# A chunked recurrence on Trainium2: the carried states and one scale split move from GpSimd to VectorE, and VectorE's waits are put in another order

## The chip, the cores and the metric

The kernel runs on one core of a Trainium2 chip. TensorE (PE) multiplies matrices into PSUM, VectorE (DVE) and GpSimd (POOL) work element by element, ScalarE (ACT) applies functions and copies, and SyncE (SP) issues the DMAs. The engines run their own programs and meet at semaphores. The metric is the device time in microseconds (us) of one execution; lower is better.

## The reference

One layer over 2,048 tokens of width 128: a layer norm, a mixer, a residual, and then a small feed-forward part with its own norm and residual. The mixer is a recurrence with two coupled states z and s for each of 32 heads with 32 state rows and 8 columns:

```python
S = 1.0 / (1.0 + dt*k + (dt*dt) * A)
z = S * (z - dt * A * s + dt * (Bz * u))
s = s + dt * z + dt * (Bx * u)
y = Cz @ z + Cx @ s                       # per head, per token
out = ((y + skip * value) * silu(gate)) @ W_out.T
```

`value` is a short causal convolution of a projection with silu, u is `value` by heads, dt and k come from a further projection, and the rows Bz, Bx, Cz, Cx are a product of `value` with `W_bc`, each divided by its norm over the 32 state rows.

## The kernel before

The 2,048 tokens are cut into 8 blocks of 256, and each block into 8 chunks of 32 steps (CH = 8, L = 32). Inside a chunk the recurrence of the coefficients is solved for all heads and chunks at once, in both directions from the middle; outputs of a chunk are then triangular products on TensorE, plus the state carried into the chunk. Block 0 and block 7 are written out, blocks 1 to 6 are a loop; work of a block overlaps that of its neighbours. Each engine's program is an order written by hand.

A block goes through these steps, with the names of the code:

- `d_rows` (TensorE), `d_copy` (ScalarE, L763) and `running_products` (VectorE, L1115) make running products of the denominators; `products_turned` and `inverse_products` (ScalarE, L774 to L783) lay them out as `pd` and make the inverse `pi` by Ln and Exp.
- `coefficients` (VectorE, L1125 to L1135) makes `alpha` ("shears", 8 instructions, L1125), corrects `pi` by a Newton step (L1129, L1131) and makes `bt`.
- `recursion` (VectorE): M = 16 steps k, and in each four pairs of instructions (L1157 a product, L1161 a sum, each once for each half of the groups), all with both inputs in SBUF. Into it, ahead of a step k, other work is hooked: `turn_values` (L1167), `row_scales` (L1176, L1178: the reciprocals of the norms), `mask_scores` part 2 (L1233) of the block before, and `gated` (L1242, L1245) of the block before.
- `split_scales`: the reciprocal rows are split into three bf16 parts, by GpSimd (L1010 to L1020) and with copies on ScalarE (L851), and spread over partitions by TensorE (`scale`, L479). There are two halves of heads, hence two splits a block.
- `operands` (VectorE, L1186), once for each half, forms the operands from the products, the scales and the recursion's result; GpSimd adds `sheared` and `added`. `mask_scores` parts 0 and 1 are hooked into it.
- `product` and `sums` (TensorE, L443, L459) and `rows_out` (ScalarE, L818, L828) make the products with `W_bc` and their norms, 8 units for each half. `scores` (L543), `outputs_local` (L557) and `outputs_state` (L565, L566) make the outputs.
- `links` (GpSimd, L1055 to L1068) makes the factors that carry a state over a chunk, `across` and `to_end`. `states` (GpSimd, L1030 to L1045) then carries the state through the 8 chunks of the block before: 44 small instructions, in a chain. `spread_states` on ScalarE (L882) copies four chunk states at a time for `outputs_state`.

GpSimd's program for a block is: `states` of the block before, the first split, `links`, `sheared`, the second split, `added`, `sheared`, `added`. After the last block its `states` run once more.

Of the kernel before, what the change touches and what calls it, by code (L numbers as in the profile page):

```python
# [56 lines left out]
def mixer_kernel(nc, a):  # L57
    with ExitStack() as ctx:
# [58 lines left out]
        part = sb("part", [P, 2, 2, G, CH])  # L117
# [17 lines left out]
        st_t, st_z, st_s = (st_all[:, i].rearrange("p (k g d) -> p k g d", k=2, g=G) for i in range(3))  # L135
# [7 lines left out]
        VD = E[:, 1, 1, 0:HU // 2]  # L143

# [123 lines left out]
        RT = 4  # L268

# [104 lines left out]
        def _(pe):  # L374
# [19 lines left out]
            def d_rows(b, gh):  # L394
# [6 lines left out]
                else:  # L401
                    pe.wait_ge(d_out, 2 * b + 1)
                for g4 in range(4):
                    g = 4 * gh + g4
                    mm = pe.matmul(ps[:, 6 + g4 // 2, TB * (g4 % 2):TB * (g4 % 2) + TB],
                                   coef[:, P * g:P * g + P], x4[:, :], start=True, stop=True)
# [208 lines left out]
            def second_half(b, before, after):  # L615
# [26 lines left out]
                if after:  # L642
                    product(b + 1, 0, 3)
                scores(b, 0, 3)
# [3 lines left out]
                scale(b, 7)  # L648
# [49 lines left out]
            value(0, 5)  # L698
            d_rows(0, 0)
# [58 lines left out]
        def _(act):  # L758
            def d_copy(b, gh):
# [3 lines left out]
                act.activation(d_rows_of[:, HG * gh:HG * gh + HG, 1:].rearrange("p (g c) l -> p g l c", c=CH),  # L763
                               over_time(psf[:, 3072:4096]), ACT.Copy).then_inc(d_out, 1)
# [105 lines left out]
            def inputs_moved(b, gh):  # L870
                act.wait_ge(kin_mm, 2 * b + gh + 1)
                act.wait_ge(st_ready, 18 * b + 1)
# [3 lines left out]
            def spread_states(b, c):  # L876
                act.wait_ge(st_ready, 18 * b + 2 * c + 9)
# [72 lines left out]
            value(0, 5)  # L950
            d_copy(0, 0)
# [32 lines left out]
        def _(pool):  # L984
# [18 lines left out]
            def split_scales(b, part):  # L1003

                own = rt[0:64, :]
                n = 10 * b + 5 * part
                if part or not isinstance(b, int) or b:
                    pool.wait_ge(rt3_ready, 8 * b + 4 * part)
                pool.wait_ge(rt_step, RT * b + 2 * part + 2)
# [6 lines left out]
                if not isinstance(b, int) or b:  # L1016
                    pool.wait_ge(r_mm, 8 * b + 4 * part - 4)
                for k in range(2):
                    rows = slice(NH * k, NH * k + NH)
                    pool.tensor_tensor(rt3[2 * NH:3 * NH, part, k, :], rt[rows, :], rt_mid[rows, :],  # L1020
                                       ALU.subtract).then_inc(split, 1)
                pool.wait_ge(split, n + 5)

            def states(b):

                pool.wait_ge(st_ready, 18 * b + 1)
                pool.wait_ge(psi_ready, 10 * b + 10)
                for i in range(2):
                    m = across[:, i, :, :, 0].unsqueeze(3).broadcast_to([P, 2, G, DH])
                    pool.tensor_tensor(part[:, i], carry[:, :], m, ALU.mult).then_inc(st_step, 1)  # L1030
                for i, src in enumerate((part[:, 0], part[:, 1])):
# [430 lines left out]
```

## Time and profile before

| | |
|---|---|
| three runs | 1010.97, 1014.93, 1016.95 us; median 1014.93 |
| the profiled execution | 1017.04 us, span of its instructions 1015.2 us |
| busy share of the span | TensorE matmul 71%, VectorE 81%, ScalarE 44%, GpSimd 44% |
| chain that ended last, shares | VectorE 32%, TensorE 27%, issue 22%, ScalarE 8%, GpSimd 6% |
| mean granted TensorE clock | 0.83 of full speed |

A busy share is a mean over stages with different limits, so the stages have to be read one by one. The chain is followed back from the last instruction to whatever released each step; "issue" is time in which the engine waited for nothing that the profile shows. In a timeline, a row with x2 holds two instructions, its time is from the start of the first to the end of the last, and the bracket at its end tells how long the engine stood idle before the row and what released it.

### The profile page before, as it was taken

Reading aid. Unit: us, or ns where it says so; the run is one execution under the profiler, and the core shown is the slowest. Engines: PE = TensorE matmul, PEld = TensorE weight load, DVE = VectorE, ACT = ScalarE, POOL = GpSimd, SP = SyncE. Lnnn points to the kernel's source line nnn. Section 1 sums busy time; section 2 is a strip of 40 time slices with the busy share of each in tenths; the row PEclk is TensorE's granted clock in tenths of the full one; section 3 lists DMA queues with packets and bytes.
Section 4 is the critical chain, followed back from the end, with each engine's and each line's share of the span. In section 5 each row is a group of like instructions: output and inputs, shape, how many; then the busy total and the mean of one; then the engine's idle time right before and its main releaser. Section 6 shows DMA issues by size and latency. Waiting matters only on the chain.

```text
span 1015.2 us, 38883 instructions
## 1 busy us (share of the span) xinstructions
PE 722.9 (71%) x16816; PEld 548.3 (54%) x16816; DVE 822.4 (81%) x1630; ACT 448.7 (44%) x613; POOL 445.4 (44%) x581
## 2 busy tenths in 40 slices
PE   3249557877678768786877777875887788735488
PEld 2236345656456556565656555654665566524456
DVE  5744986899968997899789987899689979996632
ACT  2174343726273536345453636453733545430232
POOL 3000663284435643374329442654437433943700
PEclk9578877999689978789779968997978978965589
DMA  5102200220021102210112002110211011010001
GB/s 188 47 18 88 91 0 26 68 67 28 6 89 47 44 7 74 65 46 6 44 51 68 27 24 71 47 44 7 91 47 46 6 45 43 5 30 3 4 3 42
DMA packets 19112, 44.52 MB, mean 44 GB/s; under 512 B 3072, under 2 KB 9360, under 8 KB 18800
## 3 DMA queue, kind: packets, MB, share of 16 engines
q1 hardware_dynamic: 18928, 41.82, 13.2%
q8 instruction: 146, 2.39, 1.0%
q14 instruction: 38, 0.31, 0.1%
HBM read 39.13 MB, written 2.49 MB: 41 GB/s over the span
## 4 chain that ended last, share of the span: by engine, by line
DVE 32%; PE 27%; issue 22%; ACT 8%; POOL 6%; DMA 0%; DVEq 0%; ACTq 0%; POOLq 0%
DVE ZS L1161 11%; PE ps L443 10%; DVE rec_t L1157 6%; DVE ps L1186 6%; PE ps L543 5%; PE ps L459 3%; ACT pd L774 3%; POOL rt_hi L1010 2%; POOL C L1000 2%; PE ps L520 2%; DVE AB L1186 2%; DVE E L1227 2%; PE ps L744 1%; ACT AB L776 1%; PE ps L733 1%
## 5 line engine op out<-in xcount | busy, mean ns | idle before, releaser
L443 PE MATMUL ps<-V,w_ring 128*128 128x256 f32 x1024 | 286.6, 434 | 44.6 <-ACT raw L828 19.1
L443 PEld LDWEIGHTS ps<-V,w_ring 128*128 128x128 f32 x1024 | 212.6, 216 | 93.7 <-issue 38.7
L818 ACT ACTIVATE sq<-ps 128x512 f32<-128x512 f32 x128 | 75.9, 596 | 185.7 <-PE ps L443 185.3
L1161 DVE TENSOR_TENSOR ZS<-ZS,rec_t 128x128 f32<-128x128 f32 x512 | 149.9, 331 | 0.0
L1157 DVE TENSOR_TENSOR rec_t<-AB,ZS 128x128 f32<-128x128 f32 x512 | 148.4, 328 | 0.3
L543 PE MATMUL ps<-C,raw 32*32 32x32 f32 x8192 | 101.6, 208 | 50.7 <-issue 36.2
L1000 POOL TENSOR_TENSOR C<-AB,raw 128x1024 f32<-128x1024 f32 x32 | 75.5, 2385 | 132.2 <-DVE AB L1186 132.2
L543 PEld LDWEIGHTS ps<-C,raw 32*32 32x32 f32 x8192 | 92.1, 120 | 71.8 <-issue 71.8
L1037 POOL TENSOR_TENSOR st_all<-hist,kin 128x128 f32<-128x128 f32 x64 | 70.2, 1097 | 110.3 <-ACT kin L873 105.9
L459 PE MATMUL ps<-sq,band 128*32 128x256 f32 x512 | 78.5, 434 | 27.3 <-ACT sq L818 27.3
L828 ACT ACTIVATE raw<-ps 128x512 f32<-128x512 f32 x128 | 75.2, 593 | 33.5 <-PE ps L543 31.0
L479 PE MATMUL ps<-rt,sel 96*128 96x256 bf16 x256 | 45.9, 318 | 60.0 <-ACT rt L851 24.7
L1186 DVE TENSOR_TENSOR ps<-raw,ps 128x1024 f32<-128x1024 f32 x64 | 78.0, 1220 | 11.6 <-PE ps L479 11.6
L989 POOL TENSOR_TENSOR raw<-AB,E 128x1024 f32<-128x1024 f32 x16 | 38.0, 2378 | 105.4 <-DVE AB L1186 105.4
L1186 DVE TENSOR_TENSOR AB<-ps,ZS 128x1024 f32<-128x1024 f32 x64 | 75.4, 1220 | 1.1
L882 ACT ACTIVATE vb<-hist 32x512 f32<-32x512 f32 x64 | 40.2, 628 | 74.9 <-PE ps L566 52.6
L1233 DVE TENSOR_TENSOR E<-ps,causal 128x512 f32<-128x512 f32 (+1 forms) x24 | 20.7, 864 | 59.3 <-PE ps L543 59.1
L479 PEld LDWEIGHTS ps<-rt,sel 96*128 96x128 bf16 x256 | 24.6, 109 | 81.8 <-ACT rt L851 20.6
L1010 POOL TENSOR_TENSOR rt_hi<-rt,one 64x256 bf16<-64x256 f32 x16 | 29.1, 1816 | 87.8 <-DVE rt L1178 87.8
L459 PEld LDWEIGHTS ps<-sq,band 128*32 128x32 f32 x512 | 26.7, 120 | 65.9 <-ACT sq L818 32.5
L1042 POOL TENSOR_TENSOR st_all<-st_all,across 128x128 f32<-128x128 f32 x112 | 57.6, 533 | 4.4
L566 PE MATMUL ps<-C,vb 128*32 128x32 f32 x1024 | 27.6, 205 | 31.3 <-issue 31.3
(158 smaller groups left out, 1319.8 us busy)
## 6 DMA issues: line engine op xcount, KB each, us to landing
w_ring<-in_w_bc SPq DMA_DIRECT2D x64, 512.0 KB, 3.6
x_scratch<-raw SPq DMA_DIRECT2D x1, 1024.0 KB, 3.9
xt<-in_x SPq DMA_DIRECT2D x8, 128.0 KB, 2.1
out_y<-C SPq DMA_DIRECT2D x4, 256.0 KB, 2.3
x<-x_scratch SPq DMA_DIRECT2D x7, 128.0 KB, 3.4
coef<-in_sel SPq DMA_DIRECT2D x1, 512.0 KB, 5.1
w_conv<-in_conv_w SPq DMA_DIRECT2D x1, 512.0 KB, 4.4
w_ring<-in_w SPq DMA_DIRECT2D x2, 256.0 KB, 3.1
```

The costliest lines, as they stand in the source:

```text
L443: mm = pe.matmul(ps[:, 6 + u % 2, TB * i:TB * i + TB], weights[:, half, P * g4:P * g4 + P], V[:, half, :], start=(half == 0), stop=(half = ...
L459: mm = pe.matmul(ps[32 * (q % 2):32 * (q % 2) + 32, 4, 0:TB], band[:, col:col + 32], sq[:, u % 3, TB * i:TB * i + TB], start=(m == 0 and i ...
L479: mm = pe.matmul(slot(k % 2)[:, TB * g4:TB * g4 + TB], sel3[:, col:col + P], rt3[:, gh, q % 2, :], start=True, stop=True)
L543: mm = pe.matmul(ps[rows, bank, L * (k % 16):L * (k % 16) + L], EF[comp][rows, gc, :], C_rows[rows, comp, gc // CH, gc % CH, :], start=(co ...
L818: act.activation(sq[:, u % 3, :], ps[:, 6 + u % 2, :], ACT.Square).then_inc(sq_ready, 1)
L828: act.activation(raw[:, q, gh, 512 * pair:512 * pair + 512], ps[:, 6 + u % 2, :], ACT.Copy).then_inc(raw_ready, 1)
L1000: pool.tensor_tensor(by_chunk_rows(C[:, comp, gh]), over_time(part), over_time(raw[:, 3 - comp, gh]), ALU.add).then_inc(ec_pool, 1)
L1037: pool.tensor_tensor(st_t[:, :], st[c][:, :], kin[:, c], ALU.add).then_inc(st_step, 1)
L1042: pool.tensor_tensor(dst[:, :], st_t[:, :], m, ALU.mult).then_inc(st_step, 1)
L1157: dve.tensor_tensor(rec_t[:, gh], m, two_ways(ZS, *src, r), ALU.mult).then_inc(rec_m, 1)
L1161: dve.tensor_tensor(two_ways(ZS, *new, r), two_ways(ZS, *old, r), rec_t[:, gh], op).then_inc(rec_a, 1)
L1186: dve.tensor_tensor(out, x, y, ALU.mult).then_inc(ec, 1)
```

## The change

Four things change. (1) `states` leaves GpSimd; VectorE does it in 26 wider instructions (`state_step` 0 to 25), one ahead of and one behind each pair of sums in the recursion, beginning at the recursion's pair number 14 (`ST_FIRST`); for the last block they stand behind the layer norm. (2) The first half's split goes to VectorE (`split_first`); the second half's stays on GpSimd. (3) In the recursion the hooks stand at other steps: `row_scales` at k = 2, `split_first` at 3, `turn_values` at 5; in block 0 at 13, 14 and 15. `coefficients` of blocks 1 to 7 does the Newton step before the shears, `mask_scores` part 1 moves behind two further steps of `operands`, and on TensorE `scale(b, 7)` goes ahead of the last scores. (4) In the prologue the second `d_rows` gets PSUM banks 4 and 5 and goes ahead of `value(0)`.

```diff
 # TensorE, second_half
+                scale(b, 7)
                 scores(b, 0, 3)
                 if after:
                     product(b + 1, 0, 4)
                     sums(b + 1, 0, 1)
-                scale(b, 7)
 # TensorE, prologue (ScalarE alike)
-            value(0, 5)
-            d_rows(0, 0)
+            d_rows(0, 0, 4)
+            pe.wait_ge(d_out, 1)
+            value(0)
 # ScalarE
-                act.wait_ge(st_ready, 18 * b + 2 * c + 9)
+                act.wait_ge(st_ready, 9 * b + c + 5)
 # GpSimd
             def operand_sums(b):
-                split_scales(b, 0)
                 links(b)
                 sheared(b, 0)
-                split_scales(b, 1)
+                split_scales(b)
...
             with pool.Fori(1, NB) as b:
-                states(b - 1)
                 operand_sums(b)
-            states(NB - 1)
 # VectorE, recursion
+                        if states and ST_FIRST <= n < ST_FIRST + 26:
+                            state_step(b - 1, n - ST_FIRST)
                         for gh in range(2):
                             r = slice(HG * gh, HG * gh + HG)
                             dve.wait_ge(rec_m, REC * b + n + gh + 1)
...
+                        if states and ST_FIRST <= n + 1 < ST_FIRST + 26:
+                            state_step(b - 1, n + 1 - ST_FIRST)
+            def state_carried(b):
+                dve.wait_ge(st_ready, 9 * b + 1)
+                dve.wait_ge(psi_ready, 10 * b + 10)
+                dve.tensor_tensor(part[:, :, :].rearrange("p i k g d -> p i (k g) d"), carry_rows.unsqueeze(1).broadcast_to([P, 2, 2 * G, DH]),
+                                links_of(across, 0), ALU.mult).then_inc(st_step, 1)
+            def state_entered(b, c):
+                if c == 0:
+                    dve.wait_ge(kin_ready, 2 * b + 2)
+                dve.wait_ge(st_ready, 9 * b + c + 2)
+                dve.tensor_tensor(st_t, st[c][:, :].rearrange("p k g d -> p (k g) d"),
+                                kin[:, c].rearrange("p k g d -> p (k g) d"), ALU.add).then_inc(st_step, 1)
+            def state_linked(b, c):
+                dve.wait_ge(st_step, 17 * b + 2 * c + 2)
+                dve.tensor_tensor(st_zs.rearrange("p i k g d -> p i (k g) d"), st_t.unsqueeze(1).broadcast_to([P, 2, 2 * G, DH]),
+                                links_of(across, c + 1) if c + 1 < CH else links_of(to_end, CH), ALU.mult).then_inc(st_step, 1)
+            def state_moved(b, c):
+                dve.wait_ge(st_step, 17 * b + 2 * c + 3)
+                dve.tensor_tensor(st[c + 1][:, :], st_zs[:, :, 0], st_zs[:, :, 1], ALU.add).then_inc(st_ready, 1)
...
+            def split_first(b):
...
+                dve.tensor_copy(rt_hi[0:64, :], own).then_inc(split, 1)
+                dve.wait_ge(split, n + 1)
+                dve.tensor_tensor(own, own, rt_hi[0:64, :], ALU.subtract).then_inc(split, 1)
+                dve.wait_ge(split, n + 2)
+                dve.tensor_copy(rt_mid[0:64, :], own).then_inc(split, 1)
+                dve.wait_ge(split, n + 3)
+                for k in range(2):
+                    rows = slice(NH * k, NH * k + NH)
+                    dve.tensor_tensor(rt3[2 * NH:3 * NH, 0, k, :], rt[rows, :], rt_mid[rows, :],
+                                      ALU.subtract).then_inc(split, 1)
 # VectorE, block_steps
-                hooks = {2: turn_values, 4: lambda b: row_scales(b, 0)}
+                hooks = {2: lambda b: row_scales(b, 0), 3: split_first, 5: turn_values} if before else {13: lambda b: row_scales(b, 0), 14: split_first, 15: turn_values}
...
-                operands(b, 1, after_e=lambda: after_e(1), after_t=lambda: mask_scores(b, 1))
+                operands(b, 1, after_e=lambda: after_e(1), after_scale=lambda: mask_scores(b, 1))
 # VectorE, behind the last block
             layernorm(0, EARLY, 0, 0)
+            for n in range(26):
+                state_step(NB - 1, n)
             mask_scores(NB - 1, 2)
```

In `coefficients` the eight shears become a function `shears()`, called behind the Newton step where `inverse_first` is set.

## Rows read from the trace of the kernel before

**Rows 1.** Timeline of VectorE, block 0 and what precedes it (start us, us, engine, line, what)

```profile
59.45 4.56 DVE L1115 TENSOR_TENSOR_SCAN AB<-AB,one 128x2112 f32<-128x2112 f32 x1 [5.42 <-ACT AB L763]
...
102.93 1.06 DVE L1167 TENSOR_TENSOR E<-V,ps 128x512 f32<-128x512 f32 x1 [16.13 <-PE ps L424]
...
109.84 0.42 DVE L1157 TENSOR_TENSOR rec_t<-AB,ZS 128x128 f32<-128x128 f32 x2
...
128.77 0.48 DVE L1161 TENSOR_TENSOR ZS<-ZS,rec_t 128x128 f32<-128x128 f32 x2
...
133.77 1.23 DVE L1186 TENSOR_TENSOR ps<-raw,ps 128x1024 f32<-128x1024 f32 x1 [4.28 <-PE ps L479]
```

**Rows 2.** Timeline of GpSimd in block 0

```profile
110.09 19.63 POOL L1010 TENSOR_TENSOR rt_hi<-rt,one 64x256 bf16<-64x256 f32 x1 [87.80 <-DVE rt L1178]
```

**Rows 3.** Timeline of ScalarE, same stretch

```profile
51.71 2.02 ACT L763 ACTIVATE AB<-ps 128x1024 f32<-128x1024 f32 x1 [4.62 <-issue]
...
115.00 2.42 ACT L861 ACTIVATE ub<-ps 32x512 f32<-32x512 f32 x4
...
131.18 0.85 ACT L851 ACTIVATE rt<-rt_mid 32x256 bf16<-32x256 bf16 x2 [0.57 <-POOL rt_mid L1014]
```

**Rows 4.** Timeline of VectorE, one loop block (x2: pair of instructions)

```profile
393.82 0.69 DVE L1233 TENSOR_TENSOR E<-ps,causal 128x512 f32<-128x512 f32 x1 [6.35 <-PE ps L543]
...
407.45 3.23 DVE L1125 SCALAR_TENSOR_TENSOR AB<-ps,a_ch,pd 128x256 f32<-128x256 f32 x8 [1.55 <-POOL C L1000]
...
417.63 0.49 DVE L1157 TENSOR_TENSOR rec_t<-AB,ZS 128x128 f32<-128x128 f32 x2
...
424.01 1.04 DVE L1167 TENSOR_TENSOR E<-V,ps 128x512 f32<-128x512 f32 x1 [3.06 <-PE ps L424]
...
431.01 0.40 DVE L1176 TENSOR_SCALAR rt<-rt 64x256 f32<-64x256 f32 x1
...
433.11 0.54 DVE L1157 TENSOR_TENSOR rec_t<-AB,ZS 128x128 f32<-128x128 f32 x2
...
439.93 1.22 DVE L1233 TENSOR_TENSOR E<-ps,causal 128x1024 f32<-128x1024 f32 x1 [0.21 <-PE ps L543]
...
457.69 0.68 DVE L1242 TENSOR_TENSOR YG<-SV,ps 128x512 f32<-128x512 f32 x1
...
460.84 1.23 DVE L1186 TENSOR_TENSOR ps<-raw,ps 128x1024 f32<-128x1024 f32 x1
```

**Rows 5.** Timeline of GpSimd, the same loop block

```profile
433.58 6.45 POOL L1037 TENSOR_TENSOR st_all<-hist,kin 128x128 f32<-128x128 f32 x1
```

**Rows 6.** Timeline of ScalarE, the same loop block

```profile
401.33 1.28 ACT L783 ACT_TABLE_LOAD   x1 [0.83 <-DVE ps L1186]
402.62 4.00 ACT L783 ACTIVATE pi<-AB 128x2112 f32<-128x2112 f32 x1
...
431.37 2.58 ACT L882 ACTIVATE vb<-hist 32x512 f32<-32x512 f32 x4 [2.29 <-POOL hist L1045]
```

**Rows 7.** Timeline of TensorE, the same loop block

```profile
411.95 6.62 PE L443 MATMUL ps<-V,w_ring 128*128 128x256 f32 x16 [1.98 <-issue]
...
456.01 0.20 PE L566 MATMUL ps<-C,vb 128*32 128x32 f32 x1
```

**Rows 8.** Timeline of VectorE, block 7's recursion

```profile
853.06 2.35 DVE L1135 TENSOR_TENSOR AB<-ps,pi 128x1024 f32<-128x1024 f32 x2
...
895.32 1.23 DVE L1186 TENSOR_TENSOR ps<-raw,ps 128x1024 f32<-128x1024 f32 x1
```

**Rows 9.** Timeline of VectorE, last operand steps and what follows

```profile
934.30 0.69 DVE L1233 TENSOR_TENSOR E<-ps,causal 128x512 f32<-128x512 f32 x1 [3.21 <-PE ps L543]
...
952.74 5.58 DVE L1373 TENSOR_SCALAR ZS<-xn_pad,ln_mv,ln_rstd 128x128 f32<-128x128 f32 x14
964.45 1.22 DVE L1233 TENSOR_TENSOR E<-ps,causal 128x1024 f32<-128x1024 f32 x1 [6.12 <-PE ps L543]
```

**Rows 10.** Timeline of TensorE after block 7

```profile
967.48 1.26 PE L557 MATMUL ps<-E,ub 128*32 128x32 f32 x126
```

More of the change, by code:

```diff
@@ L134, in mixer_kernel @@
         raw_flat = raw[:, :, :, :].rearrange("p q h u -> p q (h u)")
-        st_t, st_z, st_s = (st_all[:, i].rearrange("p (k g d) -> p k g d", k=2, g=G) for i in range(3))
+        st_t = st_all[:, 0].rearrange("p (a d) -> p a d", d=DH)
+        st_zs = st_all[:, 1:3].rearrange("p i (k g d) -> p i k g d", k=2, g=G)
+        carry_rows = carry[:, :].rearrange("p k g d -> p (k g) d")
         st = [hist[:, c] for c in range(CH)] + [carry]
@@ L392, in gate, with d_rows @@
                 mm.then_inc(gate_mm, 1)
-            def d_rows(b, gh):
+            def d_rows(b, gh, bank=6):
                 if gh == 1:
@@ L400, in d_rows @@
                         pe.wait_ge(v_ready, 2 * b + 2)
-                else:
+                elif bank == 6:
                     pe.wait_ge(d_out, 2 * b + 1)
@@ L758, in _, with d_copy @@
         def _(act):
-            def d_copy(b, gh):
+            def d_copy(b, gh, bank=6):
                 act.wait_ge(d_mm, 2 * b + 2 - gh)
@@ L949, in _ @@
             d_copy(0, 1)
-            value(0, 5)
-            d_copy(0, 0)
+            d_copy(0, 0, 4)
+            value(0)
             act.wait_ge(x4_stored, 64)
@@ L1132, in coefficients, with recursion @@
                                          op0=ALU.subtract, op1=ALU.mult, reverse0=True).then_inc(newton, 1)
+                if inverse_first:
+                    shears()
                 dve.wait_ge(newton, 2 * b + 2)
                 for gh in range(2):
+                    dve.wait_ge(dt_mm, 2 * b + 1 + gh)
                     dve.tensor_tensor(steps(bt, gh, 1), over_time(slot(gh)), steps(pi, gh, 1),
                                       ALU.mult).then_inc(coef_used, 1)
-            def recursion(b, between):
+            def recursion(b, between, states):
                 dve.wait_ge(coef_used, 10 * b + 10)
@@ L1178, in row_scales @@
                 dve.reciprocal(own, own).then_inc(rt_step, 1)
+            def split_first(b):
+                own = rt[0:64, :]
+                n = 10 * b
+                if not isinstance(b, int) or b:
+                    dve.wait_ge(rt3_ready, 8 * b)
+                    dve.wait_ge(r_mm, 8 * b - 4)
+                dve.wait_ge(rt_step, RT * b + 2)
+                dve.tensor_copy(rt_hi[0:64, :], own).then_inc(split, 1)
[8 more added lines that the diff above has]
+                                      ALU.subtract).then_inc(split, 1)
             def operands(b, gh, after_e=lambda: None, after_t=lambda: None, after_scale=lambda: None):
@@ L1342, in block_steps @@
                     hooks[15] = lambda b: gated(b - 1)
-                coefficients(b)
-                recursion(b, hooks)
+                coefficients(b, before)
+                recursion(b, hooks, before)
                 dve.wait_ge(rec_a, REC * b + REC)
```

82 lines of the change are left out of this document (41 added, 41 removed).

## The prediction

> **What bounds the kernel now.** I read first the chain that ended last, then the timelines of the engines at three places: block 0, one block of the loop, and the end. No engine is full; the end is set by a chain that goes from VectorE to TensorE and ScalarE and back.
>
> In block 0 VectorE stops at 86.8 us (102.93 less the 16.13 of waiting) because `turn_values`, at k = 2, waits for TensorE's `dt_inner`, which stands behind a row of products. It resumes, and then runs 48 pairs of two-SBUF-input instructions without a gap: from 109.84 to 128.77 there are 47 steps of 0.403 us [rows 1]. GpSimd's first scale split begins at 110.09 inside that stretch and takes 19.63 us, to 129.72: it ends half a microsecond after VectorE's last pair (128.77 + 0.48) [rows 1, 2]. Only then can ScalarE copy the split (its last copy ends at 132.03), TensorE spread it, and VectorE begin `operands` at 133.77 [rows 1, 3]. ScalarE was done with everything else ahead of those copies at 117.42 [rows 3].
>
> In the loop block shown the recursion lasts from 417.63 to 460.84, 43.2 us [rows 4]. Worked out: 64 pairs at 0.403 are 25.8; `turn_values` waits 3.06 for TensorE and works 1.75 (1.04, and a 512-wide transpose taken like the 0.68 of `gated`); `row_scales` 2.1 (431.01 to 433.11); `mask_scores` 0.21 + 1.22; `gated` two of 0.68. That is 35.5, and 7.7 us are left: the recursion's pairs slowed by GpSimd's `states`, which run beside them. GpSimd pays too: one 128x128 addition lasts 6.45 us, from 433.58 to 440.03, and ends when VectorE pauses for the mask [rows 4, 5].
>
> Behind the recursion stands a second chain of almost the same length. ScalarE's Exp for `pi` starts 401.33 and ends 406.62; the last products follow it on ScalarE, then TensorE's second half of products at 411.95, the scores of the block before (they release `mask_scores` at 439.93), and `outputs_state`, which ends at 456.2 [rows 4, 6, 7]. `gated` at 457.69 is 1.5 us behind that: a VectorE that were faster here could gain only this much before it waits [rows 4, 7].
>
> **The change, step by step.** *Prologue.* `d_rows(0, 0)` gets banks of its own and goes ahead of `value(0)`. ScalarE's first `d_copy` ends at 53.73 and takes 2.02; the second can follow it, to 55.75, so the running products, which waited for it, start 3.7 us before 59.45 [rows 1, 3]. `value` moves behind, but its products' rows queue on ScalarE behind `pi` anyway. All of block 0 moves by -3.7.
>
> *Block 0's recursion.* The hooks move to k = 13 to 15, so there is no stop: from 83.1 (86.8 - 3.7) the 56 pairs left take 22.6, `row_scales` 2.1, `split_first` 2.1 (below), `turn_values` 1.75: done at 111.7. The products on ScalarE end no later than 113.7 (115.00 + 2.42 - 3.7), its four split copies take four times about 0.43, to 115.5, and TensorE and VectorE follow 1.74 later as before (132.03 to 133.77): `operands` at 117.2 in place of 133.77, **-16.6 us** [rows 1, 3].
>
> *States on VectorE.* Twenty-six instructions in place of GpSimd's 44. Seventeen are 128 wide; in an unslowed stretch one of that width costs 0.20 (half of 0.403). Nine are 256 wide, which no like row shows: 512 wide stands at 0.68, less the 0.08 by which neighbours overlap (a pair's 0.48 against its step of 0.40), 0.60; a third of the way from 0.20 to 0.60 is 0.335. Sum 17 x 0.20 + 9 x 0.335 = 6.4. Each stands between two pairs of the recursion, so I take its latency as hidden; exposed it would be 0.31 and 0.45, sum 9.3; at 0.20 for all, 5.2. `split_first`: two copies near 0.43 (the 64x256 TENSOR_SCALAR's 0.40) and three subtractions near 0.42 (0.335 + 0.08), one behind the other: 2.1, between 1.6 and 2.3 [rows 4]. VectorE's recursion is then 25.8 + 6.4 + 2.1 + 2.1 + 1.75 + 1.2 + 1.35 = 40.7. The slowing goes, since GpSimd has nothing left to do from `added` to `links`.
>
> *Order behind the recursion.* `scale(b, 7)` goes ahead of the last scores, and `mask_scores(b, 1)` behind the steps that used to queue behind its 6.35 us of waiting [rows 4]. VectorE would be done with `operands` some 4.7 earlier, but `coefficients` now takes `pi` first, and Exp on ScalarE waits for VectorE only the last 0.83 before 401.33 [rows 6]; with scale 7's half microsecond of TensorE out of the way of product 5, Exp starts 1.0 earlier, `pi` is there at 405.6. From there the same 10.2 us (407.45 to 417.63) lead to the recursion: it starts at 415.8, **-1.8** [rows 4, 6].
>
> *Loop blocks 2 to 6.* VectorE alone would end at 415.8 + 40.7 = 456.5. TensorE's chain, 1.0 earlier, ends at 455.2, and `gated` (1.35) and the last four pairs (1.6) follow: 458.2. The chain decides: 460.84 - 458.2 = **-2.6 a block, -13.0 for five** [rows 4, 7]. `turn_values`, at k = 5 now, comes at about 429, behind TensorE, so its 3.06 is not paid again.
>
> *Blocks 1 and 7.* Here `turn_values` did not wait and the old recursion took 39.9 (855.41 to 895.32), under my 40.7 [rows 8]: -1.8 + 0.8 = -1.0 each, **-2.0**.
>
> *The end.* The reordering brings block 7's `operands` 3.2 forward, the wait ahead of its second mask. But the last block's `states` ran beside layernorm on GpSimd; now they follow it on VectorE, one behind the other, 9.3 us: layernorm's last scaling ends 958.32 - 3.2 = 955.1, states 964.4, mask 965.6, about where it ended before (965.67). TensorE had started `outputs_local` only at 967.48, behind transposes that move forward too; it starts now at 965.6: **-1.9** [rows 9, 10].
>
> The moved split of the second half and `links` cost nothing: GpSimd is idle there; without that cover they are what they are now.
>
> Sum: -16.6 - 13.0 - 2.0 - 1.9 = -33.5 on the profiled execution's 1017.04 (1.8 of it lies outside the span): 983.5. That execution is 2.1 above the median of the runs, so I forecast **981**.
>
> A rule of the Trainium skill speaks against the largest term. *SBUF — State Buffer*, Who interferes with whom: a VectorE instruction with two SBUF inputs contends with a GpSimd one that reads SBUF, and whichever issues first holds the shared pair for its whole instruction. By that, GpSimd would wait for one VectorE instruction, not for 48 pairs, so the 19.63 would be something of the instruction itself (third rival). Without the rule the third rival is still told by its row.
>
> **Rivals.** *1. Exposed latency (0.17).* The state steps cost 9.3 and not 6.4. For: they are one dependent chain. Against: each has a pair between itself and the next. Blocks 1 and 7 lose 2.9 each; in the loop VectorE ends at 459.4, 1.2 behind the chain: 5.8 + 6.0 = 11.8, giving 993.
>
> *2. VectorE sets the loop (0.12).* TensorE's chain shortens more than ScalarE's 1.0, for instance because the 1.98 of issue and the 6.62 for 16 products at 411.95 shrink [rows 7]. Then a block ends at 456.5, 1.7 earlier: 5 x 1.7 = 8.5, giving 973.
>
> *3. The 19.63 belongs to the first use (0.04).* The first split on GpSimd is now block 0's second, with TensorE's scales of the second half behind it; about 15 of the 16.6 would be lost again there: 996. Against: the row ends with VectorE's last pair, and 6.45 us of a plain addition end likewise.
>
> *4. Slower (0.05).* ScalarE waits in its queue for the fourth carried state (`spread_states`). It came at 431.37 [rows 6]; on VectorE I get step 10 at 434.7: 415.8 + 25 pairs (10.1) + the three hooks (5.95) + 11 steps (2.75). Behind the 2.6 of spreading stands one square (0.6), due before the last scores release the next copy at 438.9: slack 1.0. Beyond it every microsecond is lost in each of seven blocks. The gain of 33.5 is gone when that state is 5.7 later still (33.5/7 + 1.0), half a microsecond more for each of the 11 steps; at 0.6 more, 6.6 late, 7 x 5.6 = 39 is lost, 1021. Against: no row shows such a price.
>
> **Chances.** The forecast's own case has 0.62 and spans 976 to 990. The range takes in rivals 1 and 2 and the lower costs: 969 to 996. A measurement can tell about 0.5% here, 5 us. Faster 0.95 (the first case and rivals 1 to 3), and rival 4, where its price stops short, same 0.02, and else slower 0.03.
>
> **What would show it.** The changed profile should have: no GpSimd instruction over 3 us; block 0's `operands` near 117; pairs of the recursion at 0.40 with the states between them, 128-wide at 0.20; a VectorE wait for TensorE before `gated` of 1 to 2 us in the loop and none at `turn_values`; `pi` about 1 us earlier against the end of the recursion before it; 26 state instructions behind layernorm. It is wrong if the state steps stand idle between pairs, if a GpSimd split in block 0 still takes 15 us or more, or if ScalarE's spreading holds up the products.

## The result and the profile after

The changed kernel takes 981.65 us (median of 4 runs, 978.96 to 984.93) against 1014.76 us (4 runs, 1010.97 to 1016.95): ratio 0.968, 95% interval 0.964 to 0.972. The forecast was 981 (969 to 996). That the total agrees so closely is partly luck: the terms below it miss in both directions. All medians here are of runs in the chip's faster state, so one run of `vectore_all_three` in the slower one, 975.49, is left out of its median.

The page of the changed kernel, busy time and instructions of each engine, then the chain that ended last:

```profile
PE 713.6 (73%) x16816; PEld 542.6 (56%) x16816; DVE 835.0 (85%) x1878; ACT 447.3 (46%) x613; POOL 210.1 (22%) x189
...
DVE 31%; PE 29%; issue 19%; ACT 13%; POOL 2%; DVEq 0%; ACTq 0%; DMA 0%; POOLq 0%
```

Still no engine is full and the chain still goes round VectorE, TensorE and ScalarE. Where the time came from is read by setting the starts of `operands` of the eight blocks side by side, in the two profiled executions (spans 1015.2 and 977.2):

| step | start of `operands` before → after | forecast | measured |
|---|---|---|---|
| to block 0 | 133.77 → 116.08 | -16.6 | -17.7 |
| block 1 | 241.90 → 226.76 | -1.0 | +2.6 |
| blocks 2 to 6 | block 6: 789.17 → 755.78 | -13.0 | -18.3 |
| block 7 | 895.32 → 859.70 | -1.0 | -2.2 |
| end of span | 1015.2 → 977.2 | -1.9 | -2.4 |
| sum | | -33.5 | -38.0 |

The two profiled executions took 1017.04 and 978.96, the one 2.3 above its median and the other 2.7 below. So some 5 of the 38.0 lie between executions and not in the change, and a term that misses by a few microseconds here is not clear of that. Two other kernels below keep the loop of before; over blocks 2 to 6 they took 546.3 and 545.5, where the profile of before has 547.3.

VectorE's timeline after, the lines that answer to [rows 1, 4, 9]: block 0, the loop block whose recursion starts at 395.14, and the end.

```profile
55.71 4.56 DVE L1097 TENSOR_TENSOR_SCAN AB<-AB,one 128x2112 f32<-128x2112 f32 x1 [1.33 <-ACT AB L771]
...
107.91 1.05 DVE L1202 TENSOR_TENSOR E<-V,ps 128x512 f32<-128x512 f32 x1
...
116.08 1.23 DVE L1240 TENSOR_TENSOR ps<-raw,ps 128x1024 f32<-128x1024 f32 x1 [4.55 <-PE ps L486]
...
385.09 2.29 DVE L1116 TENSOR_TENSOR AB<-pd,pi 128x2048 f32<-128x2048 f32 x1 [4.48 <-ACT pi L791]
...
389.62 3.22 DVE L1108 SCALAR_TENSOR_TENSOR AB<-ps,a_ch,pd 128x256 f32<-128x256 f32 x8
...
395.14 0.49 DVE L1147 TENSOR_TENSOR rec_t<-AB,ZS 128x128 f32<-128x128 f32 x2
...
413.56 0.29 DVE L1183 TENSOR_TENSOR hist<-st_all 128x128 f32<-128x128 f32 x1
...
434.52 0.69 DVE L1296 TENSOR_TENSOR YG<-SV,ps 128x512 f32<-128x512 f32 x1 [1.70 <-PE ps L573]
...
437.86 1.23 DVE L1240 TENSOR_TENSOR ps<-raw,ps 128x1024 f32<-128x1024 f32 x1
...
917.96 0.42 DVE L1162 TENSOR_TENSOR part<-carry,across 128x256 f32<-128x256 f32 x1
...
927.60 1.22 DVE L1287 TENSOR_TENSOR E<-ps,causal 128x1024 f32<-128x1024 f32 x1
```

In block 0 `turn_values` (107.91) waits for nothing, and `operands` starts at 116.08. In the loop VectorE stands idle for 4.48 us ahead of Newton's first instruction (385.09), waiting for `pi`, with the shears queued behind; the fourth carried state is written at 413.56 + 0.29, 18.7 us behind the recursion's start; `gated` waits 1.70 for TensorE. GpSimd's first scale split, now the second half's, answers to [rows 2]:

```profile
128.15 0.60 POOL L1017 TENSOR_TENSOR rt_hi<-rt,one 64x256 bf16<-64x256 f32 x1
```

It takes 0.60 us where the one of before took 19.63. ScalarE in the same loop block answers to [rows 6]:

```profile
381.14 3.85 ACT L791 ACTIVATE pi<-AB 128x2112 f32<-128x2112 f32 x1
...
405.61 0.59 ACT L836 ACTIVATE raw<-ps 128x512 f32<-128x512 f32 x1
413.97 2.58 ACT L890 ACTIVATE vb<-hist 32x512 f32<-32x512 f32 x4 [7.77 <-DVE hist L1183]
416.57 0.60 ACT L826 ACTIVATE sq<-ps 128x512 f32<-128x512 f32 x1
417.07 0.59 ACT L836 ACTIVATE raw<-ps 128x512 f32<-128x512 f32 x1
```

ScalarE stands still for 7.77 us, from 406.2 to 413.97, because `spread_states` heads its queue and waits for VectorE's fourth state; the square and the copy behind it wait too. TensorE after, with product n for unit n of a half's eight (L450): product 2 of the next block's first half, the last scores, and product 6 of the second half in three blocks:

```profile
204.62 3.78 PE L450 MATMUL ps<-V,w_ring 128*128 128x256 f32 x8 [6.24 <-ACT raw L836]
...
314.07 1.99 PE L450 MATMUL ps<-V,w_ring 128*128 128x256 f32 x8 [0.69 <-ACT raw L836]
...
364.50 1.99 PE L450 MATMUL ps<-V,w_ring 128*128 128x256 f32 x8
...
413.87 1.46 PE L550 MATMUL ps<-C,raw 32*32 32x32 f32 x128
417.71 3.49 PE L450 MATMUL ps<-V,w_ring 128*128 128x256 f32 x8 [2.39 <-ACT raw L836]
```

Product 6 waits for the copy at 417.07. The same eight matmuls take 1.99 us or up to 3.78. The windows of the rows at 204.62 and 314.07 give the granted clock (the third number from the end, ahead of the DMA share): 0.50, that is 1.2 GHz, and 1.00, 2.4 GHz.

```profile
204.62:208.40 3.78, 3.78 (x10) 2.59 (x12) 3.78 (x15) 0.92 (x2) 0.00 (x0) 0.50 0.00 0
314.07:316.06 1.99, 1.99 (x10) 1.50 (x12) 1.99 (x8) 0.93 (x2) 0.00 (x0) 1.00 0.00 0
```

In this profile product 6 took 3.47 to 3.78 us in the four loop blocks where TensorE had stood 1.49 to 6.24 us for the copy, and 1.99 in the two where it had stood 0.69 and 0.84. So a wait there was mostly paid for twice. It is not a rule: behind waits of 1.41 to 1.83 ahead of product 0 the same execution shows 1.97 to 1.99, and `shears_first` below has 1.99 behind a wait of 1.62 at product 6.

### The profile page after: what moved, and what is told of

It reads as the page before. It is cut to its first block, busy times and chain, and to the rows that moved or that the text cites. A ratio compares the mean times of both kernels' runs of the same rounds, so it can differ in the third digit from the quotient of the medians.

```text
span 977.2 us, 38669 instructions
## 1 busy us (share of the span) xinstructions
PE 713.6 (73%) x16816; PEld 542.6 (56%) x16816; DVE 835.0 (85%) x1878; ACT 447.3 (46%) x613; POOL 210.1 (22%) x189
## 3 DMA queue, kind: packets, MB, share of 16 engines
q8 instruction: 146, 2.39, 1.0%
## 4 chain that ended last, share of the span: by engine, by line
DVE 31%; PE 29%; issue 19%; ACT 13%; POOL 2%; DVEq 0%; ACTq 0%; DMA 0%; POOLq 0%
PE ps L450 11%; DVE ps L1240 6%; DVE ZS L1153 4%; PE ps L550 4%; ACT pd L782 3%; DVE rec_t L1147 3%; PE ps L466 3%; ACT pi L791 3%; DVE AB L1240 2%; DVE E L1281 2%; DVE AB L1108 2%; PE ps L387 2%; ACT AB L784 2%; PE ps L752 1%; ACT raw L836 1%
## 5 line engine op out<-in xcount | busy, mean ns | idle before, releaser
L450 PE MATMUL ps<-V,w_ring 128*128 128x256 f32 x1024 | 279.9, 426 | 52.7 <-ACT raw L836 28.9
L450 PEld LDWEIGHTS ps<-V,w_ring 128*128 128x128 f32 x1024 | 208.0, 211 | 104.3 <-issue 41.4
L1153 DVE TENSOR_TENSOR ZS<-ZS,rec_t 128x128 f32<-128x128 f32 x512 | 129.5, 302 | 1.1
L1147 DVE TENSOR_TENSOR rec_t<-AB,ZS 128x128 f32<-128x128 f32 x512 | 128.0, 299 | 0.5
L550 PEld LDWEIGHTS ps<-C,raw 32*32 32x32 f32 x8192 | 91.2, 119 | 66.4 <-issue 66.0
L1040 POOL TENSOR_TENSOR to_end<-ZS,pi 128x128 f32<-128x128 f32 x8 | 3.6, 456 | 483.1 <-DVE ZS L1153 483.1
L890 ACT ACTIVATE vb<-hist 32x512 f32<-32x512 f32 x64 | 40.2, 628 | 115.4 <-DVE hist L1183 66.4
L466 PE MATMUL ps<-sq,band 128*32 128x256 f32 x512 | 76.2, 423 | 20.4 <-ACT sq L826 20.3
L412 PE MATMUL ps<-x,coef 128*128 128x256 f32 x128 | 40.1, 469 | 16.9 <-ACT AB L771 12.3
L771 ACT ACTIVATE AB<-ps 128x1024 f32<-128x1024 f32 x16 | 32.2, 2014 | 40.7 <-PE ps L412 36.5
L1116 DVE TENSOR_TENSOR AB<-pd,pi 128x2048 f32<-128x2048 f32 x8 | 18.3, 2292 | 35.9 <-ACT pi L791 35.9
```

The costliest lines, as they stand in the source:

```text
L412: mm = pe.matmul(ps[:, bank + g4 // 2, TB * (g4 % 2):TB * (g4 % 2) + TB], coef[:, P * g:P * g + P], x4[:, :], start=True, stop=True)
L450: mm = pe.matmul(ps[:, 6 + u % 2, TB * i:TB * i + TB], weights[:, half, P * g4:P * g4 + P], V[:, half, :], start=(half == 0), stop=(half = ...
L466: mm = pe.matmul(ps[32 * (q % 2):32 * (q % 2) + 32, 4, 0:TB], band[:, col:col + 32], sq[:, u % 3, TB * i:TB * i + TB], start=(m == 0 and i ...
L550: mm = pe.matmul(ps[rows, bank, L * (k % 16):L * (k % 16) + L], EF[comp][rows, gc, :], C_rows[rows, comp, gc // CH, gc % CH, :], start=(co ...
L890: act.activation(vb[rows, :, :, :, DH * j:DH * j + DH].rearrange("p c k g d -> p (c k g) d"), hist[rows, c:c + 4].rearrange("p c k g d -> ...
L1147: dve.tensor_tensor(rec_t[:, gh], m, two_ways(ZS, *src, r), ALU.mult).then_inc(rec_m, 1)
```

## The experiments

Each group was timed against runs of the kernel before on the same chip; ratios are to those.

| run | edit | us | ratio, 95% interval |
|---|---|---|---|
| the change | | 981.65 | 0.968 (0.964 to 0.972) |
| b0_hooks_late | before, block 0's hooks late | 999.01 | 0.985 (0.984 to 0.987) |
| prologue_only | before, new prologue | 1010.73 | 0.996 (0.994 to 0.997) |
| states_on_gpsimd | change, states back | 967.89 | 0.953 (0.951 to 0.955) |
| st_first_10 | change, states from pair 10 | 969.57 | 0.956 (0.953 to 0.959) |
| shears_first | change, shears ahead of Newton | 964.60 | 0.951 (0.947 to 0.955) |
| both_on_gpsimd | change, states and split back | 965.30 | 0.951 (0.947 to 0.955) |
| gpsimd_states_and_shears | states back, shears first | 961.98 | 0.950 (0.948 to 0.952) |
| early_states_and_shears | pair 10, shears first | 965.43 | 0.955 (0.952 to 0.958) |
| spread_behind | change, ScalarE's queue order | 968.84 | 0.959 (0.955 to 0.962) |
| old_mask_order | change, old place of scale 7 and mask | 994.87 | 0.983 (0.978 to 0.987) |
| vectore_all_three | pair 10, shears first, spread behind | 964.24 | 0.951 (0.948 to 0.954) |
| gpsimd_all_orders | both back, shears first, spread behind | 964.51 | 0.952 (0.948 to 0.956) |

### Block 0

`b0_hooks_late`: the kernel before, both splits on GpSimd, with only this:

```diff
-                hooks = {2: turn_values, 4: lambda b: row_scales(b, 0)}
+                hooks = {2: turn_values, 4: lambda b: row_scales(b, 0)} if before else {13: lambda b: row_scales(b, 0), 15: turn_values}
```

> The kernel before, with block 0's hooks alone moved: row_scales to k = 13, turn_values to k = 15; both splits stay on GpSimd. Theory (VectorE's unbroken pairs keep GpSimd out): the first split instruction begins near 107 and ends when VectorE leaves its two-input pairs, for turn_values or at the end of the recursion, so it takes 4 to 7 us in place of 19.63; operands of block 0 begin near 121 in place of 133.8, the kernel is 12 to 13 us faster. Rival (the 19.63 belongs to the instruction's first use): it takes 19 to 20 us again, operands begin near 131, the gain is at most 3 us.

Measured: some 15 us less. Its GpSimd, then its VectorE:

```profile
107.19 3.46 POOL L1010 TENSOR_TENSOR rt_hi<-rt,one 64x256 bf16<-64x256 f32 x1 [84.72 <-DVE rt L1178]
```
```profile
110.11 1.05 DVE L1167 TENSOR_TENSOR E<-V,ps 128x512 f32<-128x512 f32 x1
...
119.36 1.23 DVE L1186 TENSOR_TENSOR ps<-raw,ps 128x1024 f32<-128x1024 f32 x1 [4.52 <-PE ps L479]
```

The same first instruction on GpSimd takes 3.46 (less than the 4 to 7 expected), not 19.63, and ends at 110.65, half a microsecond after VectorE leaves its pairs for `turn_values`. It is still the program's first split, so the 19.63 does not belong to the first use; it ends where VectorE's row of pairs ends.

`prologue_only`: the kernel before with banks 4 and 5 for `d_rows(0, 0)` and `value(0)` behind it.

```diff
 # ScalarE (TensorE alike)
-            value(0, 5)
-            d_copy(0, 0)
+            d_copy(0, 0, 4)
+            value(0)
```

> The kernel before, with only the prologue's edit: the second d_rows in banks 4 and 5 and ahead of value(0), with its copy. Theory: the running products begin at 55.7 in place of 59.45 and everything behind them moves by 3.7 us, the end too. Rival: the products with W_bc set block 0 and wait for value, which now comes later; the start of operands in block 0 stays within 1 us of 133.8.

Measured: 4.5 us less (0.3 to 0.6%), near the 3.7 forecast. In its one trace the running products start at 57.02 and `operands` at 131.39, both 2.4 sooner than before; the other kernels with this prologue start the running products between 55.11 and 56.89. GpSimd's split is untouched by it:

```profile
107.70 19.63 POOL L1011 TENSOR_TENSOR rt_hi<-rt,one 64x256 bf16<-64x256 f32 x1 [85.39 <-DVE rt L1179]
```

### Where the carried states stand

`states_on_gpsimd`: the changed kernel with `states` taken off VectorE (`state_step` and its calls removed) and put back on GpSimd, behind `added` and ahead of `links`; the rest as in the change.

```diff
...
             with pool.Fori(1, NB) as b:
+                states(b - 1)
                 operand_sums(b)
+            states(NB - 1)
...
```

> The changed kernel with the carried states back on GpSimd, all else as changed (first split on VectorE, the order of waits, the prologue). Theory A (in the loop VectorE is not the bound, and ScalarE's wait for the fourth state is on the path): the pairs are slowed again by some 7 us a block, but VectorE had slack; the fourth state comes earlier than 18.7 us after the start of the recursion, ScalarE's 7.8 us of waiting for it shrinks, and the kernel is between 966 and 985. Theory B (the slowing taken away is the gain in the loop): the recursion goes back to 43 to 48 us in each of seven blocks and the kernel is at 995 to 1010.

Measured: 0.953, below the change's 0.968 with intervals that don't meet: the moved states cost time. ScalarE and TensorE in the block that answers to the one above (its recursion starts at 394.68):

```profile
409.05 2.58 ACT L889 ACTIVATE vb<-hist 32x512 f32<-32x512 f32 x4 [3.13 <-POOL hist L1051]
```
```profile
416.05 1.99 PE L449 MATMUL ps<-V,w_ring 128*128 128x256 f32 x8 [0.69 <-ACT raw L835]
```

On GpSimd the fourth state is there 14.3 us after the recursion's start, not 18.7; ScalarE's wait is 3.13 in place of 7.77, and product 6 waits 0.69 and takes 1.99, though VectorE's pairs are slowed again, to 0.60 to 0.95 us a row of two where 0.48 is usual.

`st_first_10`: the states stay on VectorE, four pairs earlier.

```diff
-        ST_FIRST = 14
+        ST_FIRST = 10
```

> The changed kernel with the first state step at the recursion's pair 10 in place of 14, so that the steps that need kin stand where kin has just come. Theory A (ScalarE's wait for the fourth state holds back the copy that frees TensorE's bank for product 6): the fourth state comes about 2 us earlier, product 6's wait of 2.4 us falls under 1, and blocks 2 to 7 gain 1 to 2 us each: 970 to 976. Rival: what holds the loop is elsewhere on TensorE's chain: within 2 us of the changed kernel, 980 to 984.

Measured: 0.956, with an interval that meets the 0.953 of GpSimd. So it is the place of the states and not the engine that costs. Of ScalarE's 66.4 us of waiting for the fourth state (below) 54.1 remain, and product 6 waits 0.69 in all of blocks 2 to 6. The waits of the changed kernel, then of this one (total, times, longest):

```profile
ACT vb L890 <- DVE hist L1183: 66.4, 8, 12.3
...
DVE YG L1296 <- PE ps L573: 14.4, 7, 3.7
```
```profile
ACT vb L890 <- DVE hist L1183: 54.1, 8, 9.1
```

`spread_behind` leaves the states where the change put them and moves only ScalarE's wait:

```diff
-                if before:
-                    spread_states(b - 1, 0)
-                rows_out(b, 1, 4, 7)
+                rows_out(b, 1, 4, 6)
+                if before:
+                    spread_states(b - 1, 0)
+                rows_out(b, 1, 6, 7)
```

> One edit to the changed kernel, on ScalarE alone: the spreading of the carried states (which waits for the fourth state) stands behind the copies of products 4 and 5 in its queue, not ahead of them. The states stay on VectorE at pair 14. Theory A (the changed kernel loses time because ScalarE stands waiting for the fourth state, 7.8 us in block 3, with the copy behind it that TensorE's product 6 waits for): product 6 waits at most 1.0 us for its copy, as in the kernel with the shears first, and then takes 1.99 in every block, not 3.5 to 3.8 as in four of six blocks; the waits at the gate (3.7, 1.5, 1.7, 1.5, 2.9, 2.6 us in blocks 1 to 6) nearly go: 967 to 973. Theory B (the wait only moves: outputs_state then waits for the spread states, or VectorE's length is the bound): 979 to 984.

Measured: 0.959, as theory A said. Its waits, and product 6 in the block that answers to 417.71:

```profile
ACT vb L890 <- DVE hist L1184: 9.8, 2, 8.1
```
```profile
412.15 1.99 PE L450 MATMUL ps<-V,w_ring 128*128 128x256 f32 x8 [0.69 <-ACT raw L836]
```

Of 66.4 us 9.8 are left, product 6 waits 0.69 to 0.73 and takes 1.99 in each of the blocks 1 to 7, and `gated` has no wait in the block shown. Here neither the states nor any cost of VectorE moved: the queue order alone is the cause of this loss, 9 to 10 us by the ratios.

### The order ahead of the recursion

`old_mask_order`: in the changed kernel scale 7 goes behind the last scores again and the mask's second part ahead of the late steps.

```diff
-                scale(b, 7)
                 scores(b, 0, 3)
...
+                scale(b, 7)
...
-                operands(b, 1, after_e=lambda: after_e(1), after_scale=lambda: mask_scores(b, 1))
+                operands(b, 1, after_e=lambda: after_e(1), after_t=lambda: mask_scores(b, 1))
```

> One edit to the changed kernel: scale 7 goes behind the last scores and products again and the mask's second part ahead of the late steps of operands, as in the kernel before. Theory A (the prediction's: this order brings pi about 1.0 us forward in each block by letting Exp start without waiting for VectorE): pi 1 us later, the recursion too, and the fourth state behind it, 7 blocks: 987 to 995. Theory B (VectorE stands waiting 4.5 us for pi behind operands anyway, and pi's time comes from TensorE's granted clock in the products): no difference, 979 to 985. Rows that tell: the wait ahead of the mask (near 0 in the changed kernel), the time from operands to pi (47 us in block 3, by the rows of the changed kernel) and VectorE's idle stretch ahead of Newton.

Measured: 0.983 against the change's 0.968, by the ratios 15 us, about 2 a block. From the start of `operands` to the end of `pi` it is 53.2 to 57.8 us, where the change has 51.9 to 55.8 (52.2 in block 3, not the 47 that the expectation took from its rows). The waits of before are back, on VectorE and on ScalarE:

```profile
377.11 0.69 DVE L1287 TENSOR_TENSOR E<-ps,causal 128x512 f32<-128x512 f32 x1 [5.81 <-PE ps L550]
```
```profile
385.19 1.28 ACT L791 ACT_TABLE_LOAD   x1 [0.84 <-DVE ps L1240]
```

`shears_first`: in the changed kernel the shears go ahead of Newton, as before.

```diff
-                coefficients(b, before)
+                coefficients(b, False)
```

> One edit to the changed kernel: the shears go ahead of Newton's two instructions again, as in the kernel before. In the changed kernel's block 3 VectorE stands idle for 4.48 us ahead of Newton (385.09) because pi ends at 384.99, and the eight shears (3.2 us) come behind it. Theory A (the changed loop is set by the fourth carried state on VectorE, which stands at a fixed place behind the recursion's start): the shears fill the idle stretch, the recursion starts about 1.3 us earlier, the fourth state and with it ScalarE's queue too, 7 blocks x 1.3 = 9: 970 to 976. Theory B (TensorE's and ScalarE's chain from pi sets the blocks, VectorE's start does not matter): VectorE only waits longer at the gate, 980 to 984. Rows that tell: idle ahead of Newton near 1 to 2 us in place of 4.48, and ScalarE's wait for the fourth state shorter by about 1.3 a block or unchanged.

Measured: 0.951, 17 us less than the change where 9 were expected. VectorE, ScalarE and TensorE in the block that answers:

```profile
381.39 3.23 DVE L1108 SCALAR_TENSOR_TENSOR AB<-ps,a_ch,pd 128x256 f32<-128x256 f32 x8 [3.19 <-PE ps L423]
384.53 2.28 DVE L1116 TENSOR_TENSOR AB<-pd,pi 128x2048 f32<-128x2048 f32 x1
```
```profile
410.21 2.59 ACT L890 ACTIVATE vb<-hist 32x512 f32<-32x512 f32 x4 [6.39 <-DVE hist L1183]
```
```profile
413.96 1.99 PE L450 MATMUL ps<-V,w_ring 128*128 128x256 f32 x8 [0.74 <-ACT raw L836]
```

The shears fill the wait, and Newton starts with no wait for `pi`: from the end of `pi` to the recursion it is 8.9 to 9.0 us in each block where it was 10.15, close to the expected 1.3. But `pi` itself ended later behind `operands`, 4.0 in sum over the seven blocks, so that only 4.4 of the expected 9 were gained there. The larger part, 11.2 us over seven blocks, lies in the recursions. In blocks 2 to 6 product 6 stands 0.69 to 1.04 and takes 1.99: the wait of 2.39 in the block shown fell to 0.74, and with it went the second price of 1.5 us.

### Are the two moves worth anything?

`both_on_gpsimd`: states and first split back on GpSimd (`split_scales` for both halves, `split_first` gone); prologue, hooks and orders of the change stay.

```diff
-                hooks = {2: lambda b: row_scales(b, 0), 3: split_first, 5: turn_values} if before else {13: lambda b: row_scales(b, 0), 14: split_first, 15: turn_values}
+                hooks = {2: lambda b: row_scales(b, 0), 5: turn_values} if before else {13: lambda b: row_scales(b, 0), 15: turn_values}
...
+                split_scales(b, 0)
                 links(b)
```

> The changed kernel with both of its headline moves undone: states and the first half's split are on GpSimd as before; what stays is the prologue, the later hooks of block 0, the early row scales and later value turn of the loop, Newton ahead of the shears, scale 7 ahead of the last scores, the mask's later place. Theory A (the gain is that of the orders and hooks; the two moves to VectorE bring nothing by themselves): 966 to 975, that is the 967.9 of the kernel with only the states moved back, plus some 2 to 3 us in block 0, where the first split on GpSimd ended with operands at 119.4 and not at 116.1. Theory B (the split on VectorE is needed, since on GpSimd it queues behind the states and beside VectorE's pairs): operands in every block of the loop wait for the scales, 2 us or more a block, 982 or more. Rows that tell: the start of block 0's operands (119 by A), and VectorE's wait for TensorE's scale ahead of operands in the loop (near 0 by A, over 2 by B).

Measured: 965.30, 0.951. The whole gain, and more, is there without either move. (My 119 for block 0 forgot the prologue: 119.36 less some 3.9 is the 115.50 measured.) The recursion's window in the change and here, with the busy time of TensorE, its loads, VectorE, ScalarE and GpSimd in that order:

```profile
395.14:437.86 42.72, 32.94 (x1214) 25.59 (x1213) 40.45 (x167) 18.79 (x36) 0.00 (x0) 0.92 0.19 54
```
```profile
390.63:431.93 41.30, 32.65 (x1220) 25.63 (x1219) 40.26 (x137) 20.27 (x36) 24.24 (x45) 0.96 0.19 56
```

VectorE is busy 40.45 us with some 30 instructions more and GpSimd silent, and 40.26 with them on GpSimd and its own pairs slowed. What it saves in one it pays in the other.

`gpsimd_states_and_shears`: `states_on_gpsimd` with the shears first.

```diff
+                states(b - 1)
                 operand_sums(b)
...
-                coefficients(b, before)
+                coefficients(b, False)
```

> The kernel with states back on GpSimd (967.9) and the shears ahead of Newton. Theory A (with the states out of VectorE's way VectorE's start of the recursion still counts): recursion starts 1.3 us earlier in seven blocks, up to 9 us: 958 to 965. Theory B (with the states on GpSimd TensorE's chain decides the blocks, and what VectorE gains it waits at the gate): 965 to 969. Rows that tell: the start of block 7's operands, near 855 in the kernel with the states moved back, and the gate's wait in the loop (0.7 to 2.4 there; over 2 in every block by B).

Measured: 961.98, 0.950: the best measured of all, below both the kernel before and the change with intervals apart, though not apart from five others of the table. The shears bring little (0.953 to 0.950) where the states are not in the way; the time lies in theory A's range, but the two intervals meet, so it does not refute B.

`early_states_and_shears`:

```diff
-        ST_FIRST = 14
+        ST_FIRST = 10
...
-                coefficients(b, before)
+                coefficients(b, False)
```

> The changed kernel with its states on VectorE, started at pair 10 in place of 14 (that alone gave 969.6), and with the shears ahead of Newton. Theory A (the fourth state still holds ScalarE's queue, 54 us in all): it comes 1.3 us earlier in each of seven blocks, 960 to 966. Theory B (from pair 10 on TensorE decides): 967 to 971. Rows that tell: ScalarE's summed wait for the fourth state (54.1 in the kernel with pair 10), and the gate's wait.

Measured: 965.43, the upper end of theory A's range. ScalarE's wait for the fourth state fell from 54.1 to 47.2 us, but by the ratio, 0.955, the kernel is no better than with the shears alone (0.951).

`vectore_all_three` adds ScalarE's edit to `early_states_and_shears`; `gpsimd_all_orders` adds it to `both_on_gpsimd` with the shears first. ScalarE's part:

```diff
-                rows_out(b, 1, 4, 7)
+                rows_out(b, 1, 4, 6)
+                if before:
+                    spread_states(b - 1, 0)
+                rows_out(b, 1, 6, 7)
```

> The changed kernel, states on VectorE, with the three repairs together: shears ahead of Newton, states from pair 10, the spreading behind the copies of products 4 and 5. Theory A (the three removed waits add as far as VectorE's own length lets them; VectorE was 98% busy in the recursion of the kernel with the shears first, so that is the floor): 955 to 962. Theory B (TensorE's chain with the granted clock decides, so the third repair adds nothing to the other two): 962 to 967.

> The same orders with both headline moves undone: states and first split on GpSimd, shears ahead of Newton, spreading behind the copies. Theory A (the moves to VectorE bring nothing by themselves; what VectorE saves by them it pays in slower pairs): within 0.5% of the kernel with the three repairs and states on VectorE, 955 to 965. Theory B (with all order waits gone, VectorE's unslowed pairs at 0.40 are worth having): 966 to 972, since GpSimd beside it slows some 20 pairs by 0.25 to 0.45 a block.

Measured: 964.24 (0.951) and 964.51 (0.952). By the first, the three removed waits do not add: the three together are no better than the shears alone. By the second, with these three orders alike on both sides, the moves are worth nothing that these runs can tell. What holds both near 964 is open. VectorE was busy 40.35 of the 41.1 us of a recursion of `shears_first`, so little is left there. The other stretch leads from `operands` to the next recursion, and there product 2, ahead of `pi`, took 1.99 in four of that run's seven blocks but 3.04 to 3.78 in all seven of `vectore_all_three`. The block that starts at 431 to 433 in both, here `vectore_all_three`, then `shears_first` (granted clock 0.52 and 1.00):

```profile
465.01 3.76 PE L450 MATMUL ps<-V,w_ring 128*128 128x256 f32 x8
```
```profile
464.44 1.99 PE L450 MATMUL ps<-V,w_ring 128*128 128x256 f32 x8
```

Block by block the two go together. In the ten profiles with the change's places of scale 7 and of the mask, `pi` ends 51.4 to 52.8 us behind the start of `operands` in the 30 blocks whose product 2 took 1.99, and 52.8 to 56.9 in the 40 others, where it took 3.01 to 3.78. That this is what holds the totals near 964 is not shown: the profile of `vectore_all_three` is of the longest of its six executions, 973.72, and `both_on_gpsimd`, no slower, has a product 2 of 1.99 in one block of seven only. No run changed that clock alone.

## Why the prediction came out right, and which steps missed

**Block 0 (-16.6; measured -17.7).** Right, and for the reason given. Late hooks alone bring 15, the prologue alone 4.5. The third rival falls by `b0_hooks_late`. The rule of the Trainium skill that it was weighed against (*SBUF — State Buffer*, Who interferes with whom: whoever issues first holds the shared pair for its whole instruction) names the right pair of instructions. What the prediction drew from it, that GpSimd would have its turn after one instruction of VectorE, the trace contradicts, with 19.63 us over 48 pairs and 3.46 when the row of pairs was broken earlier.

**The start of the recursion (-1.8 a block).** The mechanism is right and the size low. `old_mask_order` gives the order 15 us, 2.1 in each of seven blocks. The term that was too small is the 1.0 for `pi`: it came 2.6 earlier behind `operands` on average, while the way from `pi` to the recursion gave 0.85 where 0.8 was put. In the block shown `pi` ends 2.9 us earlier (52.2 in place of 55.1), with product 2 at 1.99 (364.50). The same product of that block in the kernel before, on TensorE:

```profile
383.14 3.78 PE L443 MATMUL ps<-V,w_ring 128*128 128x256 f32 x8
```

Before it took 3.18 or more in all seven blocks, after the change 1.99 in four. In those four `pi` came 2.9 to 3.5 earlier, in the three others 1.4 to 2.4. In `old_mask_order` two blocks have 1.99 as well, and `pi` there at 53.2 and 53.6, about 1.3 later than in the change's four: near the 1.0 that the order alone was given. The prediction had no term for the faster products. From operands to recursion the seven blocks gained 2.4 to 4.4.

**The step with no price: Newton ahead of the shears.** I carried 10.2 us from `pi` to the recursion over unchanged (measured: 384.99 to 395.14, 10.15), and did not ask what VectorE could do in its new idle stretch ahead of `pi`. `shears_first` answers: the kernel is 17 us faster with the shears there.

**States on VectorE.** The prices are right: 0.20 for a 128-wide step, 0.33 for a 256-wide one, hidden between pairs; VectorE's busy time is 40.45 where I had 40.7. So the first rival (exposed latency) falls. But the value of the move was never taken apart from the rest: GpSimd's slowing that it removes costs as much as it adds, and `both_on_gpsimd` is 1.7 points faster.

**Recursion (-0.8 a block in blocks 2 to 6, +0.8 in block 1).** This is the step that failed. In blocks 2 to 6 the recursions changed by +0.5, -0.5, -0.6, +0.9 and +0.1, in block 1 by +4.9. The fault lies in the fourth rival's sentence "due before the last scores release the next copy at 438.9: slack 1.0". The fourth state came where I put it, 18.7 us behind the recursion's start (434.7 less 415.8 is 18.9). But the scores ended 20.2 behind it (413.87 + 1.46 less 395.14), not 23.1, since TensorE's products were faster there: sixteen in 5.15 us in place of the 6.62 of [rows 7], and eight that had taken 3.12 in 1.99. The copy behind the spreading, one square later, was due at 20.2 and began at 417.07, 21.9. A slack of +1.0 was one of -1.7. So that rival's mechanism ran in the likeliest case as well, and cost, by `spread_behind`, 9 to 10 us (0.968 to 0.959). One of the prediction's own signs of being wrong, that ScalarE's spreading holds up the products, is thus there; the kernel is still faster because the start of the recursion gained more than forecast and the fourth state was not later than forecast. The two misses partly cancel, 5.3 gained in blocks 2 to 6 and 3.6 lost in block 1, which is why the total says little for this step.

**Second rival (VectorE sets the loop).** Not in the changed kernel, where `gated` still waited for TensorE, 14.4 us in all. In the versions near 965 VectorE is within 1 us of filling the recursion, which is what it said.

**The end (-1.9; measured -2.4).** The states stand behind layernorm for 9.7 us (917.96 to 927.68, 9.3 forecast), and layernorm's scaling takes 3.68 in place of 5.58 [rows 9] with GpSimd silent; with the states back on GpSimd beside it, in `states_on_gpsimd`, it takes 5.58 again.

By runs of their own, the gain is block 0's hooks (1.5%), the prologue (0.45%) and the order ahead of the recursion (1.5 points). `both_on_gpsimd` gains 1.5 points more than these. The earlier row scales with the later `turn_values`, whose wait of 3.06 [rows 4] is gone, are left as its likely cause: Newton's place ahead of the shears is hardly it, since undoing it cost nothing in `gpsimd_states_and_shears`. The loop's hooks had no run of their own, so the cause of this part is not shown.

## What to carry to other kernels

Price a move apart from the orders that come with it: here the reordered waits and the prologue brought all of the gain, and the two moves to VectorE brought none. When a producer moves to another engine, ask when its first needed result is there and what stands behind the waiter in that queue; the fix may be one line in the waiter's order. A slack worked out from a slow neighbour's time goes when the neighbour gets faster, so check it against the fastest time that the trace shows for the same instruction, here 1.99 beside 3.78.

## What the runs showed of the hardware

A GpSimd instruction that reads SBUF stayed out for as long as VectorE's row of two-input instructions went on, 19.63 us, where the same instruction took 0.60 with VectorE reading from PSUM beside it. Yet GpSimd's `states` in `states_on_gpsimd`, beside the same kind of pairs, took 0.58 to 0.99 us a row and VectorE paid. `b0_hooks_late` has both behind one another: the first instruction stayed out until VectorE paused for `turn_values`, the three rows behind it took 0.61 to 1.68, and VectorE's next rows of two took up to 0.96 in place of 0.48. What decides between the two wasn't tried.

TensorE's granted clock can make a short wait dear: eight matmuls took 1.99 us at 1.00 and 3.78 at 0.50. With ScalarE's queue as in the change, product 6 took 3.38 to 3.78 in five of blocks 1 to 7; with the spreading behind the copies of products 4 and 5 it took 1.99 in all seven.
